# Key-value sums, their transposition and the product with the output weights on halves of the TensorE array

## Chip, cores, metric

One Trainium2 chip, eight cores, the same program on each, one batch item of 1024 tokens per core. The metric is the device time of the slowest core in microseconds (us).

## What is computed

```python
# encoder: 4 layers on x (8, 1024, 128), H = 16 heads of 8; then a gated feed-forward network
h = layernorm(x, ln1_s, ln1_b)
q, k, v = (h @ W + b for W, b in ((Wq, bq), (Wk, bk), (Wv, bv)))      # split into heads
qp, kp = elu(q) + 1, elu(k) + 1
kv = einsum("bshd,bshm->bhmd", kp, v)                                  # key-value sums
ksum = sum(kp, axis=1)
z = 1 / (einsum("blhd,bhd->blh", qp, ksum) + 1e-6)
attn = einsum("blhd,bhmd,blh->blhm", qp, kv, z)
x = x + attn @ Wo + bo
x = x + relu(layernorm(x, ln2_s, ln2_b) @ W1 + b1) @ W2 + b2
```

All in 32-bit floats. After four layers come a final layer norm, a residual, and a network with ternary weights (512 hidden) with another residual.

## The kernel before

A core holds its 1024 tokens as a 128 x 1024 state `xc` (features on the partitions), cut into four segments of 256 tokens (two 128-token chunks each; eight chunks in all) and two tiles of 512. Keys and values are computed with the tokens on the partitions. The order of the work is written out by hand, one instruction list per engine; engines meet only through semaphores, and each engine works its own list strictly in order. There is no planner.

In each layer, the part around the change runs like this. TensorE makes keys and values of a segment (`pe_kv_hi`, `pe_kv_lo`, lines 615, 616 and 624; products of rounded parts, whose last, line 624, uses the low part of the normalised state) and the queries (`pe_q_hi`, `pe_q_lo`, lines 640 to 647). ScalarE makes the exponential of the keys into `kp` (line 479) and copies the values into `v` (line 485). VectorE finishes the keys (`dve_kp`, line 347) and the queries (`dve_qp`, line 353).

`pe_kvsum` (line 657) then adds up kp^T v over the eight chunks in one bank, `KVSUM`. A chunk of `v` is 130 columns: 128 values and two of ones, so that column 128 of the result is the sum of the keys. All 16 heads are computed against all 16, 128 x 128, though only the 16 blocks of 8 x 8 on the diagonal are wanted. The order on TensorE is: queries of tile 1 (high), sums of segment 0, `pe_kv_lo` of segment 3, low part of the queries, sums of segments 1, 2, 3. The last sets the semaphore `kvsum_mm`.

VectorE's `dve_kv_masks` then multiplies a block-diagonal 128 x 128 mask (in `cst`, loaded once) with the sum of the keys into `kbc` (line 361), the weights of the denominators, and with the key-value sums into `kvm` (line 362). TensorE meanwhile makes half of the next layer's folded weights (`pe_fold`, line 589; not in the last layer), then denominator 0 (`pe_den`, line 666), the transposition of `kvm` (`pe_kvt`, line 673, a product with `ident` in transpose mode), denominators 1 and 2, the product of the transposed sums with Wo (`pe_m`, line 679), denominator 3, and the four output products (`pe_out`, line 685). VectorE copies the transposition to `kvt` (line 367) and the product to `kvo` (line 372). ScalarE turns each denominator into its reciprocal by a logarithm and an exponential (lines 498 and 504), in the order ln 0, exp 0, ln 1, ln 2, exp 1, ln 3, exp 2, exp 3, and VectorE multiplies the queries with it into `qz` (line 377), which `pe_out` needs beside `kvo`.

GpSimd starts with constants, the first layer's weights and folds, and comes then to the low parts of the normalised state (`lo`, line 337). SyncE issues the loads.

Of the kernel before, what the change touches and what calls it, by code (L numbers as in the profile page):

```python
# [8 lines left out]
F32 = mybir.dt.float32  # L9
F32R = mybir.dt.float32r  # L10
ALU = mybir.AluOpType
ACT = mybir.ActivationFunctionType
# [3 lines left out]
CORES, T, D, H, L, HID = 8, 1024, 128, 16, 4, 512  # L16
P = 128
# [5 lines left out]
CH = T // P  # L23
TC = NT // P
SC = SEG // P
KB = HID // P
WARM_UP, KEEP_WARM = 11, 8
DK = D // H
EPS_LN, EPS_ATTN = 1e-5, 1e-6
# [2 lines left out]
OQ, OK, OW1, OW2, OWO, WCOLS = 0, D, 3 * D, 3 * D + HID, 3 * D + 2 * HID, 4 * D + 2 * HID  # L32
# [3 lines left out]

OG, OU, OH1, OH2, OD = 0, HID, 2 * HID, 2 * HID + KB * HID, 2 * HID + 2 * KB * HID
FCOLS = OD + KB * D
FSLOTS = FCOLS // NT
# [30 lines left out]
def encoder_ffn(nc, x, consts, embed, wpack, vecs, brow, fpack, out):  # L70
    with ExitStack() as ctx:
        def sb(name, shape, dt=F32, to=ctx):
            return to.enter_context(nc.sbuf_tensor(name, shape, dt))

        def sem(name):
            return ctx.enter_context(nc.semaphore(name))
# [15 lines left out]
        rf, ru, rx = (sb(n, [P, CH]) for n in ("rf", "ru", "rx"))  # L92
        ahi, alo = sb("ahi", [P, KB, T], F32R), sb("alo", [P, KB, T], F32R)
        fw = sb("fw", [P, FCOLS])
        fhi, flo = sb("fhi", [P, FCOLS], F32R), sb("flo", [P, FCOLS], F32R)
        lomax = sb("lomax", [P, FSLOTS])
        ident, rowdiff = eye[:, :], diff[:, :]
        mask, centre = cst[:, CM:CM + P], cst[:, CC:CC + P]


        lay = ExitStack()
        wall = sb("wall", [P, 2, WCOLS], F32, lay)
        whi, wlo = sb("whi", [P, 2, SPLIT], F32R, lay), sb("wlo", [P, 2, SPLIT], F32R, lay)
        br = sb("br", [P, 2, BROW], F32, lay)
        fold1, fold2 = sb("fold1", [P, 2, P], F32, lay), sb("fold2", [P, 2, P], F32, lay)
        rsum = sb("rsum", [P, 1 + KB], F32, lay)
        qp, kp, v = sb("qp", [P, T], F32, lay), sb("kp", [P, CH, D], F32, lay), sb("v", [P, CH, D + 2], F32, lay)
        emb, qz = sb("emb", [P, T], F32, lay), sb("qz", [P, T], F32, lay)
        xn0 = qp
        kbc, kvm, kvt = sb("kbc", [P, P], F32, lay), sb("kvm", [P, P], F32, lay), sb("kvt", [P, P], F32, lay)  # L110
        kvo = sb("kvo", [P, D], F32, lay)
        lay.close()


        ghi, glo = sb("ghi", [P, KB, T], F32R), sb("glo", [P, KB, T], F32R)
        g32 = sb("g32", [P, 4, NT])
# [7 lines left out]
        def bank(k):  # L124
            return banks[k][:, :]


        def sems(names):
            return [sem(n) for n in names.split()]
# [2 lines left out]
        wa_in, wb_in, br_in = ([sem(f"{n}{l}") for l in range(L)] for n in ("wa_in", "wb_in", "br_in"))  # L132
        cst_in, eye_set, vec_in, wq_in, fw_in = sems("cst_in eye_set vec_in wq_in fw_in")
        emb_in = [sem(f"emb_in{t}") for t in range(TILES)]
        set_done, br_set, v_set, ones_set, f_const = sems("set_done br_set v_set ones_set f_const")
        bn0, ag0, ln0, rs0_done, xn0_done, t0_done = sems("bn0 ag0 ln0 rs0_done xn0_done t0_done")
        plus_done, fold_in, fold_mm, fold_done, w1hi_done, w1lo_done = sems("plus_done fold_in fold_mm fold_done w1hi_done w1lo_done")
        sums_done, centred, w2hi_done, w2lo_done = sems("sums_done centred w2hi_done w2lo_done")
# [8 lines left out]
        kv_mm, q_mm, kvsum_mm, den_mm, kvt_mm, m_mm, out_mm = sems("kv_mm q_mm kvsum_mm den_mm kvt_mm m_mm out_mm")  # L147
        expk_done, v_done, kp_done, expq_done, qp_done = sems("expk_done v_done kp_done expq_done qp_done")
        kbc_done, kvm_done, kvt_done, kvo_done = sems("kbc_done kvm_done kvt_done kvo_done")
# [7 lines left out]
        gu_mm, sg_done, gr_done, grhi_done, grlo_done = *sems("gu_mm sg_done gr_done"), *(  # L157
            [sem(f"{n}{m}") for m in range(KB)] for n in ("grhi_done", "grlo_done"))
        h1_mm, g1_done, g1lo_done, h2_mm, g2_done, g2lo_done = sems("h1_mm g1_done g1lo_done h2_mm g2_done g2lo_done")
# [26 lines left out]
        KEYVALUE = (3, 0, 7, 4)  # L186
        DEN, OUT, W2OUT = (3, 0, 7, 4), (6, 3, 0, 2), (0, 0, 4, 5)
        Q = (1, 5)
        KVSUM, MBANK, CONSTS, FLAG, WARM, HEAD_WARM = 2, 6, 6, 4, 5, 7
# [21 lines left out]
            return bank(KEYVALUE[s]).rearrange("p (c d) -> p c d", d=2 * D)[:, :, 0:D]  # L211

        def values(s):
            return bank(KEYVALUE[s]).rearrange("p (c d) -> p c d", d=2 * D)[:, :, D:2 * D]


        def dve_stats0(s):
# [43 lines left out]
        def pool_eye():  # L261

            pool = nc.gpsimd
            pool.wait_ge(ones_set, 1)
            pool.affine_select(ident, ones[:, :], [[-1, P]], ALU.is_equal, 0.0, base=0, channel_multiplier=1).then_inc(eye_set, 1)
            pool.wait_ge(eye_set, 1)
            pool.affine_select(rowdiff, ident, [[0, P]], ALU.not_equal, -1.0, base=1 - P, channel_multiplier=1).then_inc(eye_set, 1)

        def act_constants():
            act = nc.scalar  # L270
# [4 lines left out]
        def folds(engine, l):  # L275

            after(engine, fold_in, 2 * l)
            after(engine, fold_mm, 2 * (l - 1))  # L280
            for fold, s, b in ((fold1, VS1, VB1), (fold2, VS2, VB2)):
                engine.tensor_scalar(fold[:, l % 2, 0:P - 1], rowdiff[:, 0:P - 1], vec[:, s + l:s + l + 1], None, ALU.mult)
                engine.tensor_copy(fold[:, l % 2, P - 1:P], vec[:, b + l:b + l + 1]).then_inc(fold_in, 1)
# [71 lines left out]
        def dve_kv_masks(l):  # L355

            dve = nc.vector
            dve.wait_ge(kvsum_mm, l + 1)
            if l == 0:
                dve.wait_ge(cst_in, 16)  # L360
            dve.tensor_tensor(kbc[:, :], mask, bank(KVSUM)[:, D:D + 1].broadcast_to([P, P]), ALU.mult).then_inc(kbc_done, 1)
            dve.tensor_tensor(kvm[:, :], bank(KVSUM)[:, 0:D], mask, ALU.mult).then_inc(kvm_done, 1)

        def dve_kvt(l):
            dve = nc.vector
            dve.wait_ge(kvt_mm, l + 1)
            dve.tensor_copy(kvt[:, :], bank(MBANK)[:, 0:P]).then_inc(kvt_done, 1)

        def dve_kvo(l):
            dve = nc.vector  # L370
# [110 lines left out]
        def act_value(l, s):  # L481
            act = nc.scalar
            act.wait_ge(kv_mm, SEGS * l + s + 1)
            after(act, kvsum_mm, l)
            act.activation(v[:, s * SC:(s + 1) * SC, 0:D], values(s), ACT.Copy).then_inc(v_done, 1)

        def act_q(l, t):
            act = nc.scalar
# [160 lines left out]
        def pe_kvsum(l, s):  # L649

            pe = nc.tensor
            if l == 0 and s == 0:
                pe.wait_ge(v_set, 1)
            pe.wait_ge(kp_done, SEGS * l + s + 1)
            pe.wait_ge(v_done, SEGS * l + s + 1)
            for c in seg_chunks(s):
                last = pe.matmul(bank(KVSUM)[:, 0:D + 2], kp[:, c, :], v[:, c, :], start=c == 0, stop=c == CH - 1)  # L657
            if s == SEGS - 1:
                last.then_inc(kvsum_mm, 1)

# [7 lines left out]
        def pe_kvt(l):  # L668
            pe = nc.tensor
            pe.wait_ge(kvm_done, l + 1)  # L670
            if l == 0:
                pe.wait_ge(cent_done, 1)
            pe.transpose(bank(MBANK)[:, 0:P], kvm[:, :], ident).then_inc(kvt_mm, 1)

        def pe_m(l):
            pe = nc.tensor
            pe.wait_ge(kvt_done, l + 1)
            pe.wait_ge(centred, l + 1)
            pe.matmul(bank(MBANK)[:, P:2 * P], kvt[:, :], wall[:, l % 2, OWO:WCOLS], start=True, stop=True).then_inc(m_mm, 1)

        def pe_out(l, s):
            pe = nc.tensor
# [365 lines left out]
        with nc.Block() as block:  # L1048
# [47 lines left out]
            @block.gpsimd  # L1096
            def _(pool):
                pool.memset(ones[:, :], 1.0).then_inc(ones_set, 1)  # L1098
                pool_eye()
                pool.memset(v[:, :, D:D + 2], 1.0).then_inc(v_set, 1)  # L1100
                pool.memset(half_neg[:, :], -0.5)
                pool.memset(eps[:, :], EPS_LN)
                pool_final_shift()
                plus(pool, 0)
                pool_qkv_lo(0)
                folds(pool, 1)
                for l in range(L):
                    new = f_slots(l - 1) if l > 0 else ()
                    lo(pool, 2 * l, 0)
                    lo(pool, 2 * l, 1)  # L1110
                    lo(pool, 2 * l, 2)
                    pool_centre(l)
                    if l == 0:
                        pool_w1_lo(0)
                    pool_w2_lo(l)
                    pool_f_lo(new[2:])
                    pool_square(2 * l + 1, 2)
                    pool_square(2 * l + 1, 3)
                    lo(pool, 2 * l + 1, 0)
                    lo(pool, 2 * l + 1, 1)  # L1120
                    lo(pool, 2 * l + 1, 2)
                    lo(pool, 2 * l + 1, 3)
                    if l < L - 1:
                        pool_qkv_lo(l + 1)
                        pool_w1_lo(l + 1)
                        pool_f_lo(f_slots(l)[:2])
                pool_ru(2)
                pool_ru(3)
                gate_lo(pool, 0, 0)
                gate_lo(pool, 0, 1)  # L1130
                pool_rx(2)
                pool_rx(3)
                gate_lo(pool, 1, 1)
                pool_ry(0)
# [392 lines left out]
```

## Time and profile before

| | us |
|---|---|
| median of 3 runs (193.62 to 194.0) | 193.86 |
| profiled execution, its own time | 195.4 |
| its span on the slowest core (core 4) | 193.7 |
| spans of the eight cores | 189.8 to 193.7 |
| TensorE (PE) busy | 176.4, 91% of the span |
| VectorE (DVE) busy | 144.5, 75% |
| ScalarE (ACT) busy | 127.0, 66% |
| GpSimd (POOL) busy | 71.9, 37% |

The profile is of one execution. PE is the matmuls and PEld the loads of their stationary operand, which overlap. A matmul's recorded duration contains its way through the array, so matmuls that follow each other closely overlap in the record; their spacing is what they cost the engine. A matmul on plain 32-bit operands leaves two records of each kind, a matmul on operands of the rounded type `fp32r` one. `x4` behind an instruction means that four records were merged into one row.

### The profile page before, as it was taken

Reading aid. Unit: us, or ns where it says so; the run is one execution under the profiler, and the core shown is the slowest. Engines: PE = TensorE matmul, PEld = TensorE weight load, DVE = VectorE, ACT = ScalarE, POOL = GpSimd, SP = SyncE. Lnnn points to the kernel's source line nnn. Section 1 sums busy time; section 2 is a strip of 40 time slices with the busy share of each in tenths; the row PEclk is TensorE's granted clock in tenths of the full one; section 3 lists DMA queues with packets and bytes.
Section 4 is the critical chain, followed back from the end, with each engine's and each line's share of the span. In section 5 each row is a group of like instructions: output and inputs, shape, how many; then the busy total and the mean of one; then the engine's idle time right before and its main releaser. Section 6 shows DMA issues by size and latency. Waiting matters only on the chain.

```text
span 193.7 us, 3123 instructions; the slowest of 8 cores (189.8 to 193.7 us)
## 1 busy us (share of the span) xinstructions
PE 176.4 (91%) x980; PEld 145.7 (75%) x980; DVE 144.5 (75%) x370; ACT 127.0 (66%) x314; POOL 71.9 (37%) x96
## 2 busy tenths in 40 slices
PE   7799999999999999999999899998389789999970
PEld 7677878878878778878898669897257558888850
DVE  6575986997887989887989788979259565555264
ACT  2367576867777857777867776557072189998461
POOL 2354347375456376456386535000334120000020
PEclk9999999999999999999999999999879999999999
DMA  4999422000050000000000000000000000000012
GB/s 69 269 301 369 169 67 97 4 0 2 0 154 12 2 0 0 2 3 0 0 3 0 2 0 0 3 2 0 7 0 0 0 0 2 3 0 0 0 41 68
DMA packets 2905, 7.98 MB, mean 41 GB/s; under 512 B 452, under 2 KB 1220, under 8 KB 2760
## 3 DMA queue, kind: packets, MB, share of 16 engines
q1 hardware_dynamic: 2744, 7.75, 13.4%
q8 instruction: 9, 0.15, 0.3%
q10 hardware_dynamic: 144, 0.02, 0.1%
q14 instruction: 8, 0.07, 0.1%
HBM read 7.25 MB, written 0.52 MB: 40 GB/s over the span
## 4 chain that ended last, share of the span: by engine, by line
PE 62%; DVE 21%; ACT 7%; issue 4%; DMA 3%; POOL 0%; DVEq 0%; ACTq 0%
PE bank L878 8%; PE bank L601 8%; PE bank L881 8%; DVE alo L388 5%; PE bank L685 4%; PE bank L589 3%; PE bank L657 3%; PE bank L666 3%; DMA vec<-vecs 3%; PE bank L707 3%; PE bank L708 2%; PE bank L632 2%; PE bank L631 2%; PE bank L630 2%; PE bank L624 2%
## 5 line engine op out<-in xcount | busy, mean ns | idle before, releaser
L337 POOL TENSOR_TENSOR hlo<-hf,hhi 127x256 fp32r<-127x256 f32 x28 | 20.6, 740 | 14.9 <-DVE hf L330 14.0
L537 POOL TENSOR_TENSOR wlo<-wall,whi 128x512 fp32r<-128x512 f32 (+1 forms) x12 | 14.3, 1193 | 19.9 <-ACT whi L434 19.9
L601 PE MATMUL bank<-sq,ones 128*128 128x256 f32 x64 | 19.0, 399 | 1.0 <-ACT sq L449 0.8
L320 DVE TENSOR_TENSOR hhi<-xc,bank 127x256 fp32r<-127x256 f32 x32 | 13.4, 419 | 8.6 <-ACT bank L473 8.2
L468 ACT ACTIVATE bank<-bank 128x256 f32<-128x256 f32 x32 | 11.7, 365 | 12.2 <-PE bank L601 11.8
L388 DVE SCALAR_TENSOR_TENSOR alo<-bank,ahi 128x512 fp32r<-128x512 f32 x32 | 19.5, 679 | 0.0
L510 ACT ACTIVATE ahi<-bank 128x512 fp32r<-128x512 f32 x32 | 16.5, 604 | 3.6 <-PE bank L716 3.6
L878 PE MATMUL bank<-ahi,fhi 128*128 128x512 f32 x40 | 16.1, 403 | 2.5 <-POOL alo L929 0.9
L449 ACT ACTIVATE sq<-xc 128x256 f32<-128x256 f32 x27 | 10.9, 414 | 9.9 <-DVE xc L394 6.3
L707 PE MATMUL bank<-hhi,whi 128*128 128x256 f32 x64 | 17.2, 304 | 0.1
L630 PE MATMUL bank<-ahi,whi 128*128 128x256 f32 (+1 forms) x48 | 16.5, 343 | 0.5 <-DVE alo L388 0.5
L881 PE MATMUL bank<-alo,fhi 128*128 128x512 f32 x40 | 15.6, 390 | 0.0
L708 PE MATMUL bank<-hhi,wlo 128*128 128x256 f32 x64 | 15.6, 280 | 0.0
L631 PE MATMUL bank<-ahi,wlo 128*128 128x256 f32 (+1 forms) x48 | 15.3, 318 | 0.0
L632 PE MATMUL bank<-alo,whi 128*128 128x256 f32 (+1 forms) x48 | 15.3, 318 | 0.0
L553 POOL TENSOR_TENSOR flo<-fw,fhi 128x512 fp32r<-128x512 f32 x11 | 13.8, 1278 | 0.0
L967 ACT ACTIVATE g<-bank,vec 128x512 f32<-128x512 f32 x16 | 11.5, 717 | 3.3 <-PE bank L881 3.2
L601 PEld LDWEIGHTS bank<-sq,ones 128*128 128x128 f32 x64 | 10.2, 188 | 4.6 <-ACT sq L449 3.2
L707 PEld LDWEIGHTS bank<-hhi,whi 128*128 128x128 f32 x64 | 12.0, 188 | 1.5 <-DVE hf L330 0.8
L878 PE MATMUL bank<-ghi,fhi 128*128 128x512 f32 x32 | 12.6, 395 | 0.0
L881 PE MATMUL bank<-glo,fhi 128*128 128x512 f32 x32 | 12.6, 392 | 0.0
L559 PE MATMUL bank<-ones 128*128 128x128 f32 x72 | 11.5, 322 | 1.1 <-POOL ones L1098 1.1
(159 smaller groups left out, 496.2 us busy)
## 6 DMA issues: line engine op xcount, KB each, us to landing
fw<-fpack SPq DMA_DIRECT2D x1, 2816.0 KB, 17.5
wall<-wpack SPq DMA_DIRECT2D x3, 448.0 KB, 3.8
wall<-wpack SPq DMA_DIRECT2D x4, 320.0 KB, 6.4
xt<-x SPq DMA_DIRECT2D x2, 256.0 KB, 5.7
emb<-embed SPq DMA_DIRECT2D x2, 256.0 KB, 5.7
out<-ob SPq DMA_DIRECT2D x4, 128.0 KB, 1.8
wall<-wpack SPq DMA_DIRECT2D x1, 256.0 KB, 8.2
wall<-wpack SPq DMA_DIRECT2D x1, 192.0 KB, 5.8
```

What stands on the lines that cost most here:

```text
L337: engine.tensor_tensor(feats(hlo)[:, seg(s)], product, feats(hhi)[:, seg(s)], ALU.subtract).then_inc(lo_done[s], 1)
L388: dve.scalar_tensor_tensor(alo[:, m, tile(t)], bank(4 * t + m), 0.0, ahi[:, m, tile(t)], ALU.max, ALU.subtract).then_inc(rlo_done, 1)
L510: act.activation(ahi[:, m, tile(t)], bank(4 * t + m), ACT.Relu).then_inc(rhi_done, 1)
L537: pool.tensor_tensor(wlo[:, l % 2, cols], wall[:, l % 2, cols], whi[:, l % 2, cols], ALU.subtract).then_inc(done, 1)
L601: pe.matmul(rstd(j, s), ones[:, :], sq[:, seg(s)], start=True, stop=True).then_inc(var_done, 1)
L630: pe.matmul(out_ap, lhi, rhi, start=start, stop=False)
L631: pe.matmul(out_ap, llo, rhi, start=False, stop=False)
L632: return pe.matmul(out_ap, lhi, rlo, start=False, stop=stop)
L707: pe.matmul(o, whi[:, l % 2, w1_cols(m)], hhi[:, seg(s)], start=s % SPT == 0, stop=False)
L708: pe.matmul(o, wlo[:, l % 2, w1_cols(m)], hhi[:, seg(s)], start=False, stop=False)
L878: pe.matmul(out_ap, fhi[:, w], xh, start=start, stop=False)
L881: return pe.matmul(out_ap, fhi[:, w], xl, start=False, stop=stop)
```

## The change

The array is used in halves for three products. In the key-value sums, the first 64 features of the keys are multiplied with the first 64 values into partitions 0 to 63 of the bank, the last 64 with the last 64 into partitions 64 to 127. The two blocks off the diagonal, which the mask put to zero, are not computed. `v` becomes 2 x 66 columns a chunk, each half with two columns of ones. `kvm` and `kvt` have 64 columns, and the mask for `kvm` is one of 64 columns, `mask2`, the sum of the two halves of the old one, made by a new GpSimd instruction behind `folds(pool, 1)`. The transposition becomes two ordinary products of a 64 x 64 half with a 64 x 64 identity, in opposite quarters of the array, and the product with Wo becomes two of 64 x 64 weights with 64 rows of Wo.

```diff
-        ... v = ..., sb("v", [P, CH, D + 2], F32, lay)
+        ... v = ..., sb("v", [P, CH, 2, VC], F32, lay)          # HALF = D // 2, VC = HALF + 2
-        kbc, kvm, kvt = sb("kbc", [P, P], F32, lay), sb("kvm", [P, P], F32, lay), sb("kvt", [P, P], F32, lay)
+        kbc, kvm, kvt = sb("kbc", [P, P], F32, lay), sb("kvm", [P, HALF], F32, lay), sb("kvt", [P, HALF], F32, lay)
+        mask2 = sb("mask2", [P, HALF], F32, lay)
...
         def values(s):
-            return bank(KEYVALUE[s]).rearrange("p (c d) -> p c d", d=2 * D)[:, :, D:2 * D]
+            return bank(KEYVALUE[s]).rearrange("p (c two h d) -> p c two h d", two=2, h=2, d=HALF)[:, :, 1]
+
+        def half(h):
+            return slice(h * HALF, (h + 1) * HALF)
...
+        def pool_mask2():
+            pool = nc.gpsimd
+            pool.wait_ge(cst_in, 16)
+            pool.tensor_tensor(mask2[:, :], mask[:, 0:HALF], mask[:, HALF:D], ALU.add).then_inc(mask2_set, 1)
...
-            dve.tensor_tensor(kbc[:, :], mask, bank(KVSUM)[:, D:D + 1].broadcast_to([P, P]), ALU.mult).then_inc(kbc_done, 1)
-            dve.tensor_tensor(kvm[:, :], bank(KVSUM)[:, 0:D], mask, ALU.mult).then_inc(kvm_done, 1)
+            dve.tensor_tensor(kbc[:, :], mask, bank(KVSUM)[:, HALF:HALF + 1].broadcast_to([P, P]), ALU.mult).then_inc(kbc_done, 1)
+            if l == 0:
+                dve.wait_ge(mask2_set, 1)
+            dve.tensor_tensor(kvm[:, :], bank(KVSUM)[:, 0:HALF], mask2[:, :], ALU.mult).then_inc(kvm_done, 1)
...
-            dve.tensor_copy(kvt[:, :], bank(MBANK)[:, 0:P]).then_inc(kvt_done, 1)
+            dve.tensor_copy(kvt[:, :], bank(MBANK)[:, 0:HALF]).then_inc(kvt_done, 1)
...
-            act.activation(v[:, s * SC:(s + 1) * SC, 0:D], values(s), ACT.Copy).then_inc(v_done, 1)
+            act.activation(v[:, s * SC:(s + 1) * SC, :, 0:HALF], values(s), ACT.Copy).then_inc(v_done, 1)
...
             for c in seg_chunks(s):
-                last = pe.matmul(bank(KVSUM)[:, 0:D + 2], kp[:, c, :], v[:, c, :], start=c == 0, stop=c == CH - 1)
+                for h in range(2):
+                    last = pe.matmul(bank(KVSUM)[half(h), 0:VC], kp[:, c, half(h)], v[:, c, h, :], start=c == 0, stop=c == CH - 1)
...
-            pe.transpose(bank(MBANK)[:, 0:P], kvm[:, :], ident).then_inc(kvt_mm, 1)
+            for h in range(2):
+                last = pe.matmul(bank(MBANK)[half(h), 0:HALF], kvm[half(h), :], ident[half(h), half(h)], start=True, stop=True)
+            last.then_inc(kvt_mm, 1)
...
-            pe.matmul(bank(MBANK)[:, P:2 * P], kvt[:, :], wall[:, l % 2, OWO:WCOLS], start=True, stop=True).then_inc(m_mm, 1)
+            for h in range(2):
+                last = pe.matmul(bank(MBANK)[half(h), P:2 * P], kvt[half(h), :], wall[half(h), l % 2, OWO:WCOLS], start=True, stop=True)
+            last.then_inc(m_mm, 1)
...
                 pool_eye()
-                pool.memset(v[:, :, D:D + 2], 1.0).then_inc(v_set, 1)
+                pool.memset(v[:, :, :, HALF:VC], 1.0).then_inc(v_set, 1)
...
                 folds(pool, 1)
+                pool_mask2()
                 for l in range(L):
```

## Rows read from the trace of the kernel before

**Rows 1.** The page, busy time of each engine: us, share of the span, instructions.

```profile
PE 176.4 (91%) x980; PEld 145.7 (75%) x980; DVE 144.5 (75%) x370; ACT 127.0 (66%) x314; POOL 71.9 (37%) x96
```

**Rows 2.** The page, the chain that ended last, by engine.

```profile
PE 62%; DVE 21%; ACT 7%; issue 4%; DMA 3%; POOL 0%; DVEq 0%; ACTq 0%
```

**Rows 3.** Groups of instructions, TensorE: busy us, mean ns, idle before.

```profile
L657 PE MATMUL bank<-v,kp 128*128 128x130 f32 x64 | 9.9, 287 | 0.5 <-DVE kp L347 0.3
...
L679 PE MATMUL bank<-wall,kvt 128*128 128x128 f32 x8 | 1.5, 274 | 0.0
```

**Rows 4.** The chain in order of time, layer 1: start us, us, what.

```profile
49.37 0.64 PE bank L657 x4
...
50.56 0.39 ACT v L485
...
51.04 0.43 DVE kp L347
```

**Rows 5.** Instructions in order of time, TensorE, layer 1: start us, us, engine, line.

```profile
50.31 1.05 PE L657 MATMUL bank<-v,kp 128*128 128x130 f32 x8
...
51.51 0.52 PEld L657 LDWEIGHTS bank<-v,kp 128*128 128x128 f32 x4 [0.34 <-DVE kp L347]
51.52 0.71 PE L657 MATMUL bank<-v,kp 128*128 128x130 f32 x4 [0.15 <-DVE kp L347]
...
53.15 0.27 PE L673 MATMUL bank<-eye,kvm 128*128 128x128 f32 x1
...
53.26 1.03 PE L666 MATMUL bank<-qp,kbc 128*128 128x256 f32 x4
...
54.12 0.39 PE L679 MATMUL bank<-wall,kvt 128*128 128x128 f32 x2
...
55.54 0.30 PEld L685 LDWEIGHTS bank<-qz,kvo 128*128 128x128 f32 x2 [0.32 <-issue]
```

**Rows 6.** The same view, TensorE at the end of the encoder.

```profile
125.92 0.61 PE L769 MATMUL bank<-gfin,xc 128*128 128x128 f32 x4
126.36 0.51 PE L772 MATMUL bank<-ones,sq 128*128 128x2 f32 x4
126.73 0.47 PE L769 MATMUL bank<-gfin,xc 128*128 128x128 f32 x2
```

**Rows 7.** The same view, layer 1: VectorE, ScalarE, and TensorE's load.

```profile
51.46 0.69 DVE L353 SCALAR_TENSOR_TENSOR qp<-qp,bank 128x512 f32<-128x512 f32 x1
...
52.27 0.29 DVE L361 TENSOR_TENSOR kbc<-cst,bank 128x128 f32<-128x128 f32 x1
...
54.98 0.37 ACT L498 ACTIVATE bank<-bank 128x256 f32<-128x256 f32 x1
...
55.66 0.42 DVE L377 TENSOR_TENSOR qz<-qp,bank 128x256 f32<-128x256 f32 x1 [0.23 <-ACT bank L504]
...
56.29 0.41 PEld L685 LDWEIGHTS bank<-qz,kvo 128*128 128x128 f32 x2
```

**Rows 8.** The same view, layer 0, end of the key-value sums.

```profile
22.29 0.74 DVE L347 SCALAR_TENSOR_TENSOR kp<-kp,bank 128x256 f32<-128x256 f32 x2
...
23.76 0.81 PE L589 MATMUL bank<-wall,fold 128*128 128x192 f32 x4
```

**Rows 9.** The same view, layer 3, ahead of the denominators.

```profile
107.91 0.69 DVE L353 SCALAR_TENSOR_TENSOR qp<-qp,bank 128x512 f32<-128x512 f32 x1
...
109.06 0.30 PEld L666 LDWEIGHTS bank<-qp,kbc 128*128 128x128 f32 x2 [0.57 <-DVE kbc L361]
```

**Rows 10.** GpSimd and SyncE in order of time; last, DMA issues with us to landing.

```profile
14.37 0.73 POOL L337 TENSOR_TENSOR hlo<-hf,hhi 127x256 fp32r<-127x256 f32 x1 [1.54 <-DVE hf L330]
...
4.52 0.74 SPq L1083 DMA_DIRECT2D cst<-consts  x1
...
cst<-consts SPq DMA_DIRECT2D x1, 128.0 KB, 8.6
```

**Rows 11.** Layer 1, busy us of each engine, then TensorE's granted clock.

```profile
48.50:56.50 8.00, 7.85 (x46) 6.24 (x45) 6.81 (x18) 6.18 (x17) 4.59 (x4) 1.00 0.13 26
```

More of the change, by code:

```diff
@@ L26 @@
 KB = HID // P
+HALF = D // 2
+VC = HALF + 2
 WARM_UP, KEEP_WARM = 11, 8
@@ L106, in encoder_ffn @@
         rsum = sb("rsum", [P, 1 + KB], F32, lay)
-        qp, kp, v = sb("qp", [P, T], F32, lay), sb("kp", [P, CH, D], F32, lay), sb("v", [P, CH, D + 2], F32, lay)
+        qp, kp, v = sb("qp", [P, T], F32, lay), sb("kp", [P, CH, D], F32, lay), sb("v", [P, CH, 2, VC], F32, lay)
         emb, qz = sb("emb", [P, T], F32, lay), sb("qz", [P, T], F32, lay)
         xn0 = qp
-        kbc, kvm, kvt = sb("kbc", [P, P], F32, lay), sb("kvm", [P, P], F32, lay), sb("kvt", [P, P], F32, lay)
+        kbc, kvm, kvt = sb("kbc", [P, P], F32, lay), sb("kvm", [P, HALF], F32, lay), sb("kvt", [P, HALF], F32, lay)
+        mask2 = sb("mask2", [P, HALF], F32, lay)
         kvo = sb("kvo", [P, D], F32, lay)
@@ L134, in encoder_ffn @@
         emb_in = [sem(f"emb_in{t}") for t in range(TILES)]
-        set_done, br_set, v_set, ones_set, f_const = sems("set_done br_set v_set ones_set f_const")
+        set_done, br_set, v_set, ones_set, f_const, mask2_set = sems("set_done br_set v_set ones_set f_const mask2_set")
         bn0, ag0, ln0, rs0_done, xn0_done, t0_done = sems("bn0 ag0 ln0 rs0_done xn0_done t0_done")
```

## The prediction

> **What bounds the kernel now.** I read four views in this order. First the page: TensorE is busy for 91% of the span [rows 1], and the chain that ended last runs through it for 62% [rows 2]. Then the groups of instructions, for the counts: each product in plain 32-bit numbers leaves two pairs of a weight load and a matmul ("passes"), so the 8 chunks of 4 layers are 64 passes on line 657, and the product with Wo is 8 on line 679 [rows 3]. The stage around the change is short, some 7.5 us a layer. Then the chain of waits in layer 1: the four passes of key-value sums of segment 0 are on it, and after them the third product of segment 3, ScalarE's copy of the values and VectorE's keys, for which the sums of segment 3 wait [rows 4]. So segments 0 and 3 are on the path. The sums of segments 1 and 2 are not: eight passes start at 50.31 and have streamed by about 51.2, and TensorE then waits until the keys are there at 51.47 [rows 4, 5]. Last the instructions in order of time, for the spacing of passes and for the slack behind each part.
>
> **What one pass costs.** One pass alone is recorded with 0.27 to 0.29 us (mean of line 657: 287 ns; the transposition: 0.27); I use 0.28. Eight passes take 1.05 us, so (1.05 - 0.28)/7 = 0.11 us from start to start [rows 3, 5]. A pass thus stays 0.28 - 0.11 = 0.17 in the array after the next has started. Where the engine had waited, a first load stands open: four passes of segment 3 take 0.71 - 0.28 = 0.43 to the start of the last, three spacings of 0.11 and 0.10 to 0.11 for the load [rows 5]. The spacing has two possible causes of the same size. By the stream: four passes of 128 columns take from 125.92 to 126.36, 0.11 each, or 0.00086 us a column, and 66 columns would take 0.055. By the load: the four behind them stream two columns only and still take from 126.36 to 126.73, 0.093 each [rows 6]; that is the cost of loading 128 weight columns. A load of 64 is not in this trace: it costs from 0.047 (in proportion) to 0.093 (no less). I take 0.055 for load and stream together, since half of the open load of 128 is that too and nothing in it looks fixed.
>
> **The change part by part.**
>
> *Key-value sums.* A chunk goes from two passes of 130 columns (0.22 us) to four of 66 with 64 weight columns, in the order low half twice, high half twice. The work per pass halves, the number doubles. If each pass waits for the one before, a chunk costs 4 x 0.055 = 0.22: nothing is gained but half of the open first load, 0.05. If a pass on one half of the columns runs beside a pass on the other, each half's own two follow each other, and a chunk costs about 2 x 0.0575 = 0.115. No row has two passes side by side, so 0.115 and 0.22 are the bounds, and 0.37 if the load does not shrink. I take 0.115: nothing the two halves write or hold is shared. Segment 0 on the path: before, 0.11 + 4 x 0.11 = 0.55; after, 0.055 + 0.23 = 0.285; -0.27. The same sum holds for segment 3, but there VectorE holds it: the mask for the denominators (line 361) stands behind line 353, which ends at 52.15 against a start of 52.27 [rows 7], so no more than -0.12 reaches the denominators.
>
> The Trainium skill (TensorE: Matmul & The Clock Gate, Part 3, "The mechanism") lets matmuls on different tiles start about 4 ns apart, from which a chunk would be an estimated 0.12; no run here shows it. It says in the same place that a weight load overlaps a running matmul only if the row group differs; the two halves share their rows, and by that a chunk would stay at 0.22 or above. The sum above goes by the rows alone.
>
> *Changes between whole and divided array.* TensorE now goes from products on the whole array to divided ones and back: around segment 0, around segments 1 to 3, around the transposition and around the product with Wo, eight changes a layer. The trace has none. Below, a change costs nothing. Above, the next load starts only when the pass in flight has left: 0.17, and then 0.055 or 0.11 of open load, 0.22 to 0.28. I take 0.17, the time that a pass demonstrably stays behind its successor's start. Entering ahead of segment 0 and of segment 3 is free, as TensorE waits for keys there anyway [rows 4, 5]. Four lie on the path in full: out of segment 0, out of segment 3, in and out of the transposition. The two at the product with Wo have slack.
>
> The Trainium skill (TensorEngine Tiling (Array Packing), "Key Properties") says that changing the tiling mode drains the engine, and this case's trace has no such change to show it; this is the rule that speaks against the change.
>
> *Transposition.* One pass (0.11 us between two denominators, starts 53.15 and 53.26) becomes four of 64 columns on opposite quarters: 2 x 0.055 = 0.11 side by side, 0.22 one by one. I take +0, with two changes +0.34. It lies on the path, for the denominators behind it feed ScalarE, which has them back to back.
>
> *Product with Wo.* Two passes of 128 (0.22) become four: 0.22 side by side, 0.44 one by one. Behind it are denominator 3 and the four output products. ScalarE takes up denominator 3 at 54.98, the reciprocal reaches VectorE at 55.66 and is used by 56.08, while the third output's load starts at 56.29, 0.21 later; the second output's load has 0.32 of idle ahead of it [rows 5, 7]. So about 0.20 is hidden: 0.34 - 0.20 = +0.14.
>
> *VectorE, ScalarE, GpSimd.* The masked sums and the copy of the transposition shrink from 128 to 64 columns, some 0.065 us each (half of the difference between 256 columns, 0.42, and 128, 0.29 [rows 7]). Both end before TensorE asks for them, cover is the denominators on TensorE; I count 0. If denominators didn't cover them they would give back 0.13 a layer. The copy of the values moves as many elements: 0. GpSimd adds two half masks once, in its queue ahead of the first low part (line 337). That one starts at 14.37 after 1.54 us of idle; the constants' transfer is issued at 4.52 and lands 8.6 later, at 13.1 [rows 10]. The new addition has 64 columns; even at the 0.74 us of one of 256 it ends at 13.9. It costs 0; were the transfer 0.5 us later, the queue would begin to slip.
>
> *Sum.* Layers 1 and 2: segment 0 -0.27 + 0.17; segment 3 -0.27 + 0.17; transposition +0.34; Wo +0.14: +0.28 each. Layer 3 has no folding product ahead of the denominators; TensorE waits there 0.57 us for the mask [rows 9], which hides the change after segment 3, and VectorE's line 353 (end 108.6) allows -0.12: -0.10 - 0.12 + 0.34 + 0.14 = +0.26. Layer 0: segment 0 gives nothing, since VectorE's row sums and keys set the next step. The keys of segment 3 are there at 23.03 [rows 8]; the folding product starts at 23.07 + 0.285 + 0.17 = 23.53 in place of 23.76: -0.23 + 0.34 + 0.14 = +0.25. Together 0.56 + 0.26 + 0.25 = **+1.1 us**. The profiled execution took 195.4 us (span 193.7, 1.7 around it) and would take 196.5; the median of the runs is 193.86, so the forecast is **194.9 us**, +0.6%. TensorE was granted its upper clock (1.00) throughout this stage of layer 1, with 7.85 of 8 us busy [rows 11]; I count no change of it.
>
> **Rivals.**
>
> *A: halves run side by side and a change costs nothing.* For it: going into transpose mode and out again costs nothing visible today, the next pass starting at the usual 0.11 [rows 5]. Layers 1 to 3: -0.27 - 0.12 = -0.39; layer 0: 23.355 - 23.76 = -0.40; together -1.6, **192.3 us**. It decides below a change price of 0.17 - 1.1/22 = 0.12 (22 is the slope: about six changes in each of four layers, less the hidden ones).
>
> *C: one pass after another, changes free.* For it: every load in the trace starts when the pass before begins, one at a time; the loads then set the pace. Seven open loads -0.05 each, transposition +0.11 in four layers, Wo inside its slack: +0.1, **193.9 us**.
>
> *D: one after another, and changes cost.* Layers 1 and 2: 2 x (-0.05 + 0.12) + (0.11 + 0.25) + (0.22 + 0.25 - 0.20) = +0.77 at a price of 0.125 and +1.0 at 0.17; over four layers 3 to 4 us, **197.2 us**. A load that does not shrink with its columns ends here too: +0.15 a chunk in four chunks of a layer gives 2.4. Against it: the free way into transpose mode and out, as in A.
>
> *E: the new addition on GpSimd delays the first low part.* It needs the transfer to land over 0.5 us later than now; 2 in 100, inside the numbers of D.
>
> **How the numbers follow.** Forecast (B) 0.30, A 0.28, C 0.20, D 0.22; B is likeliest, narrowly. The range goes from A's 192.3, less 0.1, to the upper part of D: 192.2 to 197.5, leaving out some 0.04 below and 0.10 above. B's own range, for a change price of 0.10 to 0.25, is 193.4 to 196.7. About 0.2% is what runs of this kernel can tell from no change. A is faster, C mostly the same (0.13; 0.04 faster, 0.03 slower), B slower by 0.22, the same by 0.07 and faster by 0.01, D slower: faster 0.33, same 0.20, slower 0.47.
>
> **What would show it.** In the new trace: passes of line 657 in pairs closer than 0.03 us (side by side) or evenly 0.055 apart (one by one) or 0.09 apart (load doesn't shrink); a gap ahead of the first product after each divided one of 0.2 to 0.3 us from start to start where 0.11 stood (changes cost); the second output's load still idle ahead (Wo's slack); line 337's first start still at 14.4. I would be wrong most simply if changes are free, or if both the overlap is missing and changes cost their full 0.28.

## Result and profile after

The changed kernel takes 196.1 us (median of 21 runs) beside 194.44 us of the kernel before (21 runs), 1.7 us more. The ratio is 1.010, interval 1.0083 to 1.0118, which is 1.6 to 2.3 us on a time of 194. It compares fast runs alone: one run of the kernel before, at 209.95 us, was in the chip's slower state. The forecast was +1.1 us: the time lies in the stated range and the way (slower) is right, but the sum gave little more than half of what the traces show.

In the traces I took, on each of the eight cores, the distance from the start of the last normalised segment of layer 0 (line 320 before, 333 after) to the start of the last low part of the feed-forward values in layer 3 (line 388 before, 403 after), and cut it after each layer. The eight cores agree within 0.2 us, so the medians can be compared (each column is a median by itself, so the layers do not add up exactly):

| us | layer 0 | layer 1 | layer 2 | layer 3 | together |
|---|---|---|---|---|---|
| before | 22.29 | 28.92 | 27.28 | 27.33 | 105.80 |
| after | 22.75 | 29.47 | 27.77 | 27.72 | 107.72 |
| difference | +0.46 | +0.55 | +0.49 | +0.39 | +1.93 |
| forecast | +0.25 | +0.28 | +0.28 | +0.26 | +1.07 |

The page of the changed kernel, first the busy times, then the chain by engine, against [rows 1, 2]:

```profile
PE 176.6 (91%) x1064; PEld 142.4 (73%) x1064; DVE 144.3 (74%) x370; ACT 127.8 (66%) x314; POOL 72.1 (37%) x97
...
PE 63%; DVE 23%; ACT 8%; issue 4%; POOL 1%; DVEq 0%; ACTq 0%; POOLq 0%
```

Busy time hardly moves; the page alone would not show where 1.9 us went. Nor is it the clock: TensorE was granted 1.00 in this stage of layer 1 (48 to 56 us) here too, as in [rows 11]. The group of the sums in the changed kernel (busy us, mean ns, idle before), against [rows 3], shows that they did get cheaper, from 9.9 to 6.5 us:

```profile
L673 PE MATMUL bank<-v,kp 128*64 128x66 f32 x128 | 6.5, 232 | 1.3 <-DVE kp L360 1.3
```

The changed kernel's instructions in order of time (start us, us, engine, line) in layer 1, core 1, first the sums and what follows them, against [rows 4, 5]. L639 is the third product of segment 3, L604 the folding product:

```profile
48.10 0.45 PE L673 MATMUL bank<-v,kp 128*64 128x66 f32 x8
...
48.48 0.30 PEld L639 LDWEIGHTS bank<-whi,hlo 128*128 128x128 f32 x2
...
49.14 0.69 PE L673 MATMUL bank<-v,kp 128*64 128x66 f32 x16
...
50.26 0.45 PE L673 MATMUL bank<-v,kp 128*64 128x66 f32 x8 [0.43 <-DVE kp L360]
...
50.64 0.62 PEld L604 LDWEIGHTS bank<-wall,fold 128*128 128x128 f32 x4
```

Sixteen passes take 0.69 us, the last of them its whole 0.23: (0.69 - 0.23)/15 = 0.031 from start to start. One pass alone would stream for 0.055 by the prediction's estimate. So they do run two by two. Single records of this trace stand in pairs: the two starts of a pair are 6 to 7 ns apart, the pairs 58 ns. A chunk costs 0.12, forecast 0.115.

The other half of the story is the gap behind them. The last of the eight passes of segment 0 starts at 48.10 + 0.45 - 0.22 = 48.33; the next load, that of a whole-array product, starts only at 48.48 and its 0.11 stands open. With nothing in the way the next product would have followed after 0.06; it follows after 0.26. The change out costs 0.20. It has two parts: the stream of the last pass ends at 48.33 + 0.06 = 48.39, the load waits 0.09 more, and then it is hidden behind nothing, 0.11.

Then the denominators (L682), the transposition (L690) and the product with Wo (L698), and what hangs on denominator 3, against [rows 5, 7]:

```profile
51.39 0.59 PE L682 MATMUL bank<-qp,kbc 128*128 128x256 f32 x2
...
51.91 0.20 PEld L690 LDWEIGHTS bank<-eye,kvm 64*64 64x64 f32 x4 [0.33 <-issue]
...
52.18 0.73 PEld L682 LDWEIGHTS bank<-qp,kbc 128*128 128x128 f32 x4
...
53.24 0.20 PEld L698 LDWEIGHTS bank<-wall,kvt 64*64 64x64 f32 x4 [0.33 <-issue]
...
53.60 0.30 PEld L682 LDWEIGHTS bank<-qp,kbc 128*128 128x128 f32 x2 [0.17 <-issue]
...
54.34 0.37 ACT L513 ACTIVATE bank<-bank 128x256 f32<-128x256 f32 x1 [0.35 <-PE bank L682]
...
55.02 0.42 DVE L392 TENSOR_TENSOR qz<-qp,bank 128x256 f32<-128x256 f32 x1 [0.57 <-ACT bank L519]
```

Three of the changes show in the rows of the weight load: `0.33 <-issue` ahead of the divided ones, `0.17 <-issue` ahead of the whole one behind the product with Wo. These are waits that no semaphore explains. Denominator 0's second pass starts at 51.39 + 0.59 - 0.38 = 51.60 (a pass of 256 columns is recorded with 0.38) and streams for some 0.215 (from the denominators in [rows 5]: (1.03 - 0.38)/3), until 51.82; the load of the transposition starts at 51.91 and stands open for 0.055: the change in costs 0.15. Here too the load waits 0.09 behind the end of the stream. In the single records of all eight cores of the changed kernel it is 0.09 to 0.10 at each change behind streams of 64 columns or more where nothing else holds the load, in and out alike, on halves and on quarters; what makes the way out dearer is the open load, of 128 columns and not of 64. Two more rows of the kernel before, same view, denominators 0 and 3 of layer 1, serve as the reference:

```profile
52.72 0.59 PE L666 MATMUL bank<-qp,kbc 128*128 128x256 f32 x2
...
54.34 0.60 PE L666 MATMUL bank<-qp,kbc 128*128 128x256 f32 x2
```

From denominator 0 to the stream of denominator 1 it is 52.18 + 0.11 - 51.39 = 0.90 us, where it was 53.26 - 52.72 = 0.54. And ScalarE takes up denominator 3 2.95 us after denominator 0 started, where it was 54.98 - 52.72 = 2.26.

### The profile page after: what moved, and what is told of

Read it like the earlier page. It is cut to its first block, busy times and chain, and to the rows that moved or that the text cites. A ratio compares the mean times of both kernels' runs of the same rounds, so it can differ in the third digit from the quotient of the medians.

```text
span 194.2 us, 3292 instructions; the slowest of 8 cores (192.4 to 194.2 us)
## 1 busy us (share of the span) xinstructions
PE 176.6 (91%) x1064; PEld 142.4 (73%) x1064; DVE 144.3 (74%) x370; ACT 127.8 (66%) x314; POOL 72.1 (37%) x97
## 4 chain that ended last, share of the span: by engine, by line
PE 63%; DVE 23%; ACT 8%; issue 4%; POOL 1%; DVEq 0%; ACTq 0%; POOLq 0%
PE bank L898 8%; PE bank L616 8%; PE bank L901 8%; DVE alo L403 5%; PE bank L682 5%; PE bank L574 3%; PE bank L604 3%; PE bank L727 3%; PE bank L639 3%; PE bank L728 2%; PE bank L647 2%; PE bank L645 2%; PE bank L646 2%; DVE xt L857 2%; ACT sq L464 2%
## 5 line engine op out<-in xcount | busy, mean ns | idle before, releaser
L483 ACT ACTIVATE bank<-bank 128x256 f32<-128x256 f32 x32 | 11.7, 366 | 12.0 <-PE bank L616 11.6
L488 ACT ACTIVATE bank<-bank 128x256 f32<-128x256 f32 x32 | 12.0, 374 | 0.7
```

## Experiments

All ratios are against the kernel before, measured on the same chip. "Trace" is the sum over the four layers of the distance described above.

**Halved sums only, and the rest only.** The first pair splits the change.

```diff
 # sums_only, against the changed kernel
-            dve.tensor_tensor(kvm[:, :], bank(KVSUM)[:, 0:HALF], mask2[:, :], ALU.mult).then_inc(kvm_done, 1)
+            dve.tensor_tensor(kvm[:, :].rearrange("p (h d) -> p h d", d=HALF), bank(KVSUM)[:, 0:HALF].unsqueeze(1).broadcast_to([P, 2, HALF]),
+                              mask.rearrange("p (h d) -> p h d", d=HALF), ALU.mult).then_inc(kvm_done, 1)
...
 # kvt, pe_kvt and pe_m as in the kernel before; no mask2
```

> The key-value sums on halves of the array, transposition and product with Wo on the whole array as before (the 64 columns of the sums are read twice and masked to 128 columns, so the GpSimd mask is not needed). Theory (halves run side by side, a change between whole and divided array costs 0.15 us in and 0.20 us out): segment 0 and segment 3 each give back 0.06 us in layers 1 and 2, layers 0 and 3 give back about 0.28 each; together -0.8 us, ratio to the kernel before 0.996. Rival (the halved sums themselves lose, by their doubled number of passes): ratio above 1.00.

Measured: 0.9962 (0.994 to 0.9984), trace -0.71 us. The theory's 0.996 is met: the halved sums by themselves are a gain.

```diff
 # transposition_and_wo, against the kernel before
-            pe.transpose(bank(MBANK)[:, 0:P], kvm[:, :], ident).then_inc(kvt_mm, 1)
+            for h in range(2):
+                last = pe.matmul(bank(MBANK)[half(h), 0:64], kvm[half(h), half(h)], ident[half(h), half(h)], start=True, stop=True)
+            last.then_inc(kvt_mm, 1)
...
-            pe.matmul(bank(MBANK)[:, P:2 * P], kvt[:, :], wall[:, l % 2, OWO:WCOLS], start=True, stop=True).then_inc(m_mm, 1)
+            for h in range(2):
+                last = pe.matmul(bank(MBANK)[half(h), P:2 * P], kvt[half(h), :], wall[half(h), l % 2, OWO:WCOLS], start=True, stop=True)
+            last.then_inc(m_mm, 1)
 # and kvt of 64 columns
```

> The other part alone: key-value sums whole, transposition and product with Wo on quarters of the array. Theory (each of the two costs its pair of changes, 0.35 us, in full on the path, because denominator 3 stands behind both): 0.7 us a layer, 2.6 to 2.8 us, ratio 1.013 to 1.014. Rival, the prediction's slack behind the product with Wo: 0.34 + 0.14 a layer, +1.9 us, ratio 1.010. Rival (the loss comes from the sums): ratio near 1.00.

Measured: 1.0133 (1.0097 to 1.0168), trace +2.61 us. The two parts add up: -0.71 + 2.61 = +1.90, the whole change +1.93. The loss lies in the transposition and the product with Wo.

**The product with Wo alone.**

```diff
 # wo_only, against the kernel before
-            pe.matmul(bank(MBANK)[:, P:2 * P], kvt[:, :], wall[:, l % 2, OWO:WCOLS], start=True, stop=True).then_inc(m_mm, 1)
+            for h in range(2):
+                last = pe.matmul(bank(MBANK)[half(h), P:2 * P], kvt[half(h), half(h)], wall[half(h), l % 2, OWO:WCOLS], start=True, stop=True)
+            last.then_inc(m_mm, 1)
```

> Only the product with Wo on quarters of the array. Theory (it delays denominator 3, on which ScalarE, the third product of VectorE and the squares behind it hang, by 0.35 us): +1.4 us, ratio 1.007. Rival, the prediction's slack of 0.20: +0.6 us, ratio 1.003. Rival (hidden altogether): 1.000.

Measured: 1.0104 (1.0064 to 1.0144), trace +1.24 us: +0.29, +0.30, +0.28 and +0.32 in the layers. A pair of changes costs 0.35, so of the slack of 0.20 that I had counted on only 0.05 exists. The timed ratio alone would say 2.0 us; its interval reaches down to just what the trace shows (1.24 on 194 is 1.0064). For the transposition 2.61 - 1.24 = 1.37 us are left in four layers, 0.34 a layer.

**The product with Wo behind denominator 3.**

```diff
 # wo_behind_den3, against the changed kernel
                     pe_den(l, 2)
+                    pe_den(l, 3)
                     pe_m(l)
-                    pe_den(l, 3)
```

> The changed kernel with the product with Wo behind denominator 3. Theory (its cost reaches the end through denominator 3): denominator 3 comes 0.55 us earlier, the output products some 0.4 us later, the squares' first sum some 0.2 us earlier a layer; -0.8 us against the changed kernel, ratio to the kernel before 1.005 to 1.007. Rival (its cost reaches the end through the output products, which wait for kvo): slower than the changed kernel, above 1.012.

Measured: 1.0098 (1.007 to 1.0125), trace +2.03 against the +1.93 of the changed kernel: no gain. My theory missed and so did the rival, which had expected more. Denominator 3 does come 0.56 us earlier. But VectorE's queue has the copy to `kvo` (line 387) ahead of the second and third `qz` (line 392). VectorE and the load of the output product in this kernel (start us, us, engine, line; layer 1, core 0):

```profile
56.55 0.29 DVE L387 COPY kvo<-bank 128x128 f32<-128x128 f32 x1 [0.71 <-PE bank L698]
...
56.76 0.74 DVE L392 TENSOR_TENSOR qz<-qp,bank 128x256 f32<-128x256 f32 x2
56.89 0.73 PEld L705 LDWEIGHTS bank<-qz,kvo 128*128 128x128 f32 x4 [0.63 <-DVE kvo L387]
```

VectorE is idle for 0.71 us until the Wo product is there, and the two `qz` behind it wait as well. The output products start 56.90 - 53.79 = 3.11 behind denominator 0 in place of 54.14 - 51.39 = 2.75. I read this as two paths of about equal length out of this stage, one through denominator 3 and one through `kvo`, with the Wo product of the changed kernel ahead of both; that fits the two orders, but no run separates the paths.

**A pair of changes by itself.** One whole-array product put on two halves, with the same streamed columns and sums.

```diff
 # den2_divided, against the kernel before
-            pe.matmul(bank(DEN[s])[:, 0:SEG], kbc[:, :], qp[:, seg(s)], start=True, stop=True).then_inc(den_mm, 1)
+            if s == 2:
+                for h in range(2):
+                    last = pe.matmul(bank(DEN[s])[half(h), 0:SEG], kbc[:, half(h)], qp[:, seg(s)], start=True, stop=True)
+                last.then_inc(den_mm, 1)
+            else:
+                pe.matmul(bank(DEN[s])[:, 0:SEG], kbc[:, :], qp[:, seg(s)], start=True, stop=True).then_inc(den_mm, 1)
```

> The kernel before with one product of each layer, denominator 2, on two halves of 64 weight columns; same sums, same streamed columns, nothing else changed. It measures a pair of changes (whole to halves and back) by itself. Theory (a change in costs 0.15 us, out 0.20): the distance from denominator 2 to the product with Wo grows by 0.35 us in every layer, +1.2 to 1.4 us, ratio 1.006 to 1.007. Rival (the price belongs to small operands, quarters and short streams, not to the change): ratio 1.000 to 1.001.

Measured: 1.0084 (1.0049 to 1.0118), trace +1.25. TensorE in this kernel, layer 1 (start us, us, engine, line; L675 is a whole denominator, L672 the divided one):

```profile
51.97 0.59 PE L675 MATMUL bank<-qp,kbc 128*128 128x256 f32 x2
...
53.04 0.65 PE L672 MATMUL bank<-qp,kbc 128*64 128x256 f32 x4
...
53.95 0.60 PE L675 MATMUL bank<-qp,kbc 128*128 128x256 f32 x2
```

From denominator 0 to denominator 3 it is 1.98 us, where it was 54.34 - 52.72 = 1.62 in the kernel before: +0.36, with nothing else changed. The timed ratio is a little above the 1.006 to 1.007 that I expected, but its interval holds the 1.0064 of the trace. The price belongs neither to short streams nor to quarters. That a divided product costs this by itself is not yet excluded; the next run does it.

**No change in between.** The opposite: everything from the sums to denominator 3 on halves.

```diff
 # divided_throughout, against sums_only: the same for the folding product of the next layer, pe_den, pe_kvt and pe_m, as here
-            pe.matmul(bank(DEN[s])[:, 0:SEG], kbc[:, :], qp[:, seg(s)], start=True, stop=True).then_inc(den_mm, 1)
+            for h in range(2):
+                last = pe.matmul(bank(DEN[s])[half(h), 0:SEG], kbc[:, half(h)], qp[:, seg(s)], start=True, stop=True)
+            last.then_inc(den_mm, 1)
...
-            pe.transpose(bank(MBANK)[:, 0:P], kvm[:, :], ident).then_inc(kvt_mm, 1)
+            for h in range(2):
+                last = pe.matmul(bank(MBANK)[half(h), 0:P], kvm[:, half(h)], ident, start=True, stop=True)
+            last.then_inc(kvt_mm, 1)
```

> The sums on halves, and every TensorE product from there to denominator 3 on two halves of 64 weight columns too (folding product, denominators, transposition as a plain product, product with Wo), so that no change lies between them; the change back falls where the output products wait for kvo anyway. Theory (only the change costs, a divided product does not): against the version with halved sums only, the change of 0.14 to 0.20 us behind segment 3 goes and the transposition costs 0.11 more, in three or four layers; 0 to -0.3 us, ratio to the kernel before 0.994 to 0.997. Rival (each divided product loses by itself): seven more divided products a layer at 0.1 us or more, ratio above 1.01.

Measured: 0.9969 (0.9938 to 1.0000), trace -0.90, 0.19 better than halved sums alone. By the traces seven more divided products a layer cost nothing; the timed intervals overlap and cannot tell the two kernels apart.

**Segment 0 later.** The sums of segment 0 lie on the path in the kernel before, and they alone force a pair of changes of their own.

```diff
 # before_seg0_later against the kernel before; the same edit in the others of this name
-                    pe_kvsum(l, 0)
                     pe_kv_lo(l, 3)
                     pe_q_lo(l, 1)
                     if l == 0:
                         pe_constants()
-                    for s in range(1, SEGS):
+                    for s in range(SEGS):
                         pe_kvsum(l, s)
```

> The kernel before with the key-value sums of segment 0 moved behind the low parts of segment 3 and of the queries, ahead of segment 1; nothing divided. Theory (segment 0 lies on the path at its old place, 0.55 us, and hides in the wait for the keys of segment 3 at the new one): -0.5 us in each of layers 1 to 3, little in layer 0, -1.6 us, ratio 0.992. Rival (the next step is held by ScalarE or VectorE): ratio 0.998 to 1.000.

Measured: 0.992 (0.9896 to 0.9945), trace -1.55: 0.00 in layer 0, then -0.49, -0.53 and -0.53.

> The halved sums with transposition and Wo product whole, and segment 0 moved as well, which also takes out one pair of changes. Theory: the two gains add up but for the part that segment 0 had gained by halving; -0.49 us more in layers 1 to 3 than with halved sums alone, -2.2 to -2.4 us, ratio 0.988. Rival (the keys of segment 3 are held by ScalarE and the gain is not additive): ratio 0.992 to 0.994.

Measured: 0.9915 (0.9875 to 0.9955), trace -2.45. Its second measurement:

> Halved sums, the rest whole, segment 0 moved: a second measurement beside the fully divided version on the same chip. Theory from its trace: 2.2 us less than the kernel before, ratio 0.988. Rival (the halving gives nothing once segment 0 is moved): 0.992, as with segment 0 moved alone.

Measured: 0.9894 (0.9854 to 0.9933), trace -2.47. The two traces agree to 0.02 and say 0.987; the medians are a little higher and their intervals reach to 0.985 and to 0.996. That the halving adds 0.9 us to the move is shown by the traces; the timed intervals alone would not tell 0.987 from 0.992.

> All products from the sums to denominator 3 on halves, and segment 0 moved behind the low parts: one change in and one out per layer, the one in lying in no wait, the one out in the wait for kvo. Theory: 0.08 us a layer better than halved sums with segment 0 moved in layers 0 to 2, 0.06 worse in layer 3; ratio to the kernel before 0.987 to 0.989. Rival (the divided products cost by themselves): slower than halved sums with segment 0 moved by over 0.5 us.

Measured: 0.9853 (0.9825 to 0.9882), median 191.36 us, trace -2.61. This is the fastest version here, 0.14 to 0.16 us ahead of the one before it by the traces; the timed intervals of these two overlap. The ratio came out below the 0.987 that I expected, the trace alone would say 0.987. TensorE in it, layer 1, core 5 (start us, us, engine, line; L599 fold, L681 denominators, L690 transposition, L698 Wo, L705 outputs):

```profile
48.84 1.57 PE L671 MATMUL bank<-v,kp 128*64 128x66 f32 x32
50.23 0.82 PE L599 MATMUL bank<-wall,fold 128*64 128x192 f32 x8
50.88 0.60 PE L681 MATMUL bank<-qp,kbc 128*64 128x256 f32 x4
51.32 0.39 PE L690 MATMUL bank<-eye,kvm 128*64 128x128 f32 x4
51.53 1.03 PE L681 MATMUL bank<-qp,kbc 128*64 128x256 f32 x8
52.40 0.39 PE L698 MATMUL bank<-wall,kvt 128*64 128x128 f32 x4
52.62 0.60 PE L681 MATMUL bank<-qp,kbc 128*64 128x256 f32 x4
53.22 1.31 PE L705 MATMUL bank<-qz,kvo 128*128 128x256 f32 x4
```

Eight divided passes of 256 columns take 1.03 us, exactly what four whole ones take in [rows 5]; no gap stands between products that are all divided the same way.

**Half after half.** Do two halves run side by side only when they alternate in the queue?

```diff
 # half_after_half, against sums_only
-            for c in seg_chunks(s):
-                for h in range(2):
+            for h in range(2):
+                for c in seg_chunks(s):
                     last = pe.matmul(bank(KVSUM)[half(h), 0:VC], kp[:, c, half(h)], v[:, c, h, :], start=c == 0, stop=c == CH - 1)
```

> Halved sums only, but within a segment first both chunks of the low half of the columns, then both of the high half, in place of low and high in turn. Same passes, same operands. Theory (two passes run side by side only if they are for different halves and stand near each other in the queue): if the engine takes them strictly in order, six of eight passes of a segment have their own half in front of them and cost 0.055 each, a segment 0.40 us in place of 0.23; segments 0 and 3 lose 0.17 each, +1.0 us against halved sums in turn, ratio to the kernel before 1.000 to 1.002. Rival (the queue is deep enough to pull the other half forward over four passes): ratio 0.996, spacing as in turn.

Measured: 0.9977 (0.9952 to 1.0001), trace -0.65, within 0.06 of alternating halves. The theory of strict order fell. The sums of segment 0 and of segments 1 and 2 in this kernel, layer 1, core 7 (start us, us, engine, line):

```profile
48.39 0.46 PE L665 MATMUL bank<-v,kp 128*64 128x66 f32 x8
...
49.44 0.74 PE L665 MATMUL bank<-v,kp 128*64 128x66 f32 x16
```

Eight take 0.46 and sixteen 0.74, where alternating halves take 0.45 and 0.69. The first eight single records start in pairs 13 ns apart, 58 ns from pair to pair; in turn the two of a pair are 6 to 7 ns apart. In turn, passes of one half follow each other every 58 ns, so two that start 13 ns apart must be of different halves, though four of one half stand ahead in the queue. So TensorE must bring passes of the other half forward past those that stand in front of them. A record does not tell which half it belongs to, so how far ahead it reaches, and why sixteen passes lose 0.05 us, stays open.

**GpSimd's addition of the masks, later.**

```diff
 # mask_later, against the changed kernel
-                pool_mask2()
                 for l in range(L):
...
                     lo(pool, 2 * l, 2)
+                    if l == 0:
+                        pool_mask2()
```

> The changed kernel with GpSimd's addition of the two half masks behind the third low part of layer 0. Theory (on cores where the constants land late, the addition holds the first low part back, but the slowest core is seldom one of them): start of the sums of layer 0 up to 1 us earlier on one or two cores, median time against the changed kernel unchanged, ratio to the kernel before 1.008 to 1.010. Rival (the addition is part of the loss): ratio 1.006 or less.

Measured: 1.0099 (1.0068 to 1.0131), trace +1.91. It is no part of the loss. It was not free everywhere, though: GpSimd on core 4 of the changed kernel (start us, us, engine, line):

```profile
14.47 0.32 POOL L280 TENSOR_TENSOR mask<-cst 128x64 f32<-128x64 f32 x1 [3.38 <-DMA cst<-consts]
14.75 2.09 POOL L350 TENSOR_TENSOR hlo<-hf,hhi 127x256 fp32r<-127x256 f32 x3
```

The constants landed late there. Core 1, whose first normalised segment starts at the same time (11.74), has its first low part at 12.62 in place of 14.75 and the sums of layer 0 at 19.17 in place of 20.14. On two more cores the first low part was late (2.03 and 1.28 us behind the first normalised segment, where it is 0.89 on core 1 and 3.01 on core 4), but their sums were not. None of the three was the slowest core. With the addition moved, no core shows any of this.

## Why the prediction was right or wrong

The way, the range and the mechanism (halves run side by side, changes cost) came out; the sum was too low by 0.9 us in the traces. By parts, over four layers: the sums -0.85 forecast and -0.71 measured, the transposition +1.36 and +1.37, the product with Wo +0.56 and +1.24.

- **Halves run side by side: right.** Forecast 0.115 us a chunk, measured 0.12. By the Trainium skill's 4 ns between tiles (TensorE: Matmul & The Clock Gate, Part 3, "The mechanism") it would be an estimated 0.12; the trace has 6 to 7 ns between the two starts of a pair. The rule in the same place that weight loads overlap a running matmul only if the row group differs does not hold here: the halves share their rows, and the loads keep up with a pair of passes every 58 ns.
- **A change costs: right, but the size by luck.** Forecast 0.17 each way; measured 0.15 in and 0.20 out, 0.35 a pair against 0.34. The make-up was wrong: I took 0.17 for the time until the pass in flight has left the array, and left out the open load. The load waits only 0.09 behind the end of the stream, and 0.055 or 0.11 of open load come on top. The two errors cancel. That TensorE drains at a change of the tiling mode, as the Trainium skill says (TensorEngine Tiling (Array Packing), "Key Properties"), agrees with this wait and with the 0.36 us that one divided denominator adds. Segments 0 and 3 leave by the dearer side, so their net is -0.07 each and not -0.10: some +0.06 a layer in layers 1 and 2, where the run with halved sums alone measured -0.10 and -0.13 against -0.20 forecast.
- **Transposition: right.** +0.34 forecast, 0.90 - 0.54 = +0.36 measured from denominator 0 to 1 in layer 1.
- **Product with Wo: the term that was mis-sized.** Forecast +0.14, since 0.20 of slack lay ahead of the third output's load. Measured +0.30 a layer (trace of the product alone, +1.24 in four). The slack was read on TensorE, but behind denominator 3 the path goes through ScalarE and VectorE. The third `qz` needs the reciprocal of denominator 2, not of 3 as I wrote; but its exponential stands behind the logarithm of denominator 3 in ScalarE's list, so it waits for denominator 3 all the same. The third `qz` in turn stands in VectorE's queue ahead of the first addition of the attention to the state (line 382 before, 397 after), and on that hang the squares and their sums. The chain in order of time in the changed kernel, layer 1, core 1 (start us, us, what):

```profile
53.67 0.64 PE bank L682 x2
...
54.34 0.37 ACT bank L513
54.71 0.29 ACT bank L519
...
55.02 0.42 DVE qz L392
55.44 0.41 DVE xc L397
...
55.87 0.43 ACT sq L464
```

  The kernel before has the same order behind its third `qz`, layer 1, core 4 (start us, us, engine, line), so it was to be seen there:

```profile
55.99 0.87 DVE L382 SCALAR_TENSOR_TENSOR xc<-bank,cent,xc 128x256 f32<-128x256 f32 x2
...
56.51 0.81 ACT L449 ACTIVATE sq<-xc 128x256 f32<-128x256 f32 x2 [0.61 <-DVE xc L382]
```

  In the changed kernel ScalarE takes up denominator 3 0.69 later, counted from denominator 0 (2.95 against 2.26), and the third `qz` is 0.69 later too (55.02 - 51.39 = 3.63 against 55.66 - 52.72 = 2.94). Nothing was absorbed up to there. This is 0.7 of the 0.9 us that the forecast was low (1.24 - 0.56).
- **Layer 0: one entry was not free, but hardly counts.** I counted the way into the halves ahead of segment 0 as hidden by the wait for the keys. In layer 0 there is no such wait. The load of the sums in layer 0 of the changed kernel, core 1 (start us, us, engine, line):

```profile
19.17 0.32 PEld L673 LDWEIGHTS bank<-v,kp 128*64 128x64 f32 x8 [0.36 <-issue]
```

  `<-issue` and no key: the wait is the change itself. The load starts 2.67 us behind the last normalised segment on all cores, 2.35 before. But the load before was hidden behind a query product, and its stream started at 2.57; now it starts at 2.67 + 0.055, 0.15 later, the price of a change in. Little of that is left further on: with the sums alone on halves layer 0 gains 0.19, against 0.23 forecast. Layer 0 loses 0.46 in all against a forecast of 0.25, and 0.15 of the difference is the product with Wo (+0.29 in this layer against +0.14).
- **GpSimd: its price 0 held for the median** and failed on three cores, where the constants landed late against the first normalised segment. The margin of 0.5 us was read on one core, where the first normalised segment starts at 13.47 and the constants land at 13.1; on core 4 of the changed kernel these are 11.74 and about 14.4.
- **VectorE's shorter copies gave nothing back: right,** they end before TensorE asks: in layer 1 the copy of the transposition at 52.52, the load that reads it starts at 53.24.

## What to carry over

Two products on halves of the array do run together, but going from the whole array to the divided one and back costs about 0.35 us, here as much as three whole passes of 128 columns. So divide a stretch, not a product: keep neighbours that gain nothing on halves too, put the switch where TensorE waits anyway, and group what is divided. And read slack at the end of the chain it feeds, through every in-order queue on the way, not on the engine that is delayed.

## What the runs showed of the hardware

- Passes on two column halves start in pairs 6 to 7 ns apart, one pair every 58 ns for 66 columns; a load of 64 columns keeps that pace.
- The order of the halves in the queue hardly matters: 0.46 us for eight passes half after half and 0.45 in turn, 0.74 and 0.69 for sixteen.
- At a change the weight load starts 0.09 us behind the end of the last stream and stands open: 0.15 us in (64 columns to load), 0.20 out (128 columns), on halves and on quarters alike.
- A divided pass costs nothing by itself: eight of 256 columns in 1.03 us, as four whole ones.
- The price of a change is the same for halves of 64 columns (0.36 us for the pair at one denominator) as for quarters of 64 x 64 (0.36 at the transposition).
